# The seam between a macaron layer's first stage and its attention heads: mix, loads and maxima in another order

### What is the reference?

```python
x = x + 0.5 * ffn(layernorm(x))          # x: (4, 2048, 256), float32
x = x + attn(layernorm(x))               # 16 heads of 16
x = x + 0.5 * ffn(layernorm(x))

def ffn(x):
    x_prev = concatenate([zeros, x[:, :-1]], axis=1)
    xr = mu_r * x + (1 - mu_r) * x_prev
    xk = mu_k * x + (1 - mu_k) * x_prev
    return sigmoid(xr @ W_r.T) * (square(relu(xk @ W_k.T)) @ W_v.T)

def attn(x):
    q, k, v = split(x @ qkv_w.T + qkv_b)
    q, k = q * cos + rotate_half(q) * sin, k * cos + rotate_half(k) * sin
    return (softmax(q @ k.T * hd ** -0.5) @ v) @ proj_w.T + proj_b
```

### What does the change do?

- From step 8 of the first stage on, VectorE computes the whole mix of the next chunk (k and r) before it rotates the previous one; until then the r mix stayed between the cosine products.
- SyncE asks for head 1's keys at the head of the first stage's last step, ahead of the store of a low half.
- The low halves of chunk 14 are subtracted on GpSimd and not on VectorE.
- Five pairs of head 1's maxima come before head 0, where eight came; head 0's first three blocks carry three pairs each, where they carried two.
- The sines of the last chunk are added after the maxima of head 0's blocks 0 and 1, and ScalarE makes the last high halves in block 3, where it made them in block 1.

```diff
@@ -54,11 +54,16 @@
 AHEAD_UNITS = 16
+AHEAD_FIRST = 10
 def max_units(n, step):
+    if n == 0:
+        todo = [(1, u) for u in range(AHEAD_FIRST, UNITS)] + [(2, u) for u in range(AHEAD_UNITS)]
+        begin = 4 * step + 2 * min(step, 3)
+        return todo[begin:begin + (6 if step < 3 else 4)]
     todo = [(1, u) for u in range(AHEAD_UNITS, UNITS)] + [(2, u) for u in range(AHEAD_UNITS)]
...
@@ SyncE
             def step1(c):
+                if c == LAST:
+                    batch_stored(1)
+                    sp.wait_ge(f1.rps, 2 * LAST)
+                    for half in (0, TILE):
+                        load_keys(0, 1, half)
                 if 2 <= c < CHUNKS:
                     store_low(c - 2)
...
                 if c == LAST:
-                    batch_stored(1)
-                    sp.wait_ge(f1.rps, 2 * LAST)
-                    for half in (0, TILE):
-                        load_keys(0, 1, half)
                     sp.wait_ge(f1.kps, 2 * CHUNKS)
                     for half in (0, TILE):
                         load_queries(0, 1, half)
...
@@ GpSimd
-            def last_low_halves():
-                pool.wait_ge(high_s, 2 * CHUNKS)
-                pool.wait_ge(low_s, 2 * LAST)
+            def low_halves(c):
+                pool.wait_ge(high_s, 2 * c + 2)
+                pool.wait_ge(low_s, 2 * c)
                 for a in range(2):
-                    part = rot_last[:, a, :, :]
+                    part = rotated(c)[:, a, :, :]
                     nc.gpsimd.tensor_tensor(part.bitcast(F32R), part, high[:, 2 * a:2 * a + 2, :], ALU.subtract).then_inc(low_s, 1)
...
+                if c == CHUNKS:
+                    sine_products(c - 1, 0)
+                    low_halves(c - 2)
+                    sine_products(c - 1, 1)
+                    return
...
-            last_low_halves()
+            low_halves(LAST)
@@ ScalarE
             def high_halves(c, a):
                 act.wait_ge(rot_s, 2 * c + 1 + a)
+                if c == LAST:
+                    act.wait_ge(low_s, 2 * c)
...
-                    if n == 0 and s == 1:
+                    if n == 0 and s == 3:
                         high_halves(LAST, 0)
                         high_halves(LAST, 1)
@@ VectorE, rotate(c)
                     cosine_product(c, 2 * a)
                     cosine_product(c, 2 * a + 1)
-                    if a == 0 and has(c + 2):
+                    if a == 0 and c + 1 < EARLY_STEP:
                         mix_r(f1, c + 2)
                     early_maximum(c + 1, 1)
@@ VectorE, step1(c)
-                if has(c + 1):
-                    mix_k(f1, c + 1)
+                mix_k(f1, c + 1)
+                if c == 0 or c >= EARLY_STEP:
+                    mix_r(f1, c + 1)
                 if has(c - 1):
                     rotate(c - 1)
-                elif has(c + 1):
-                    mix_r(f1, c + 1)
@@ VectorE, last_steps
                 cosine_product(LAST, 1)
-                early_maximum(CHUNKS, 1)
-                low_halves(LAST - 1)
-                early_maximum(CHUNKS, 1)
+                early_maximum(CHUNKS, 2)
                 cosine_product(LAST, 2)
                 cosine_product(LAST, 3)
-                add_sines(LAST, 0)
-                maximum(1, 1, EARLY_PAIRS - PAIRS)
-                add_sines(LAST, 1)
-                for pair in range(EARLY_PAIRS - PAIRS + 1, AHEAD_UNITS // 2):
+                for pair in range(EARLY_PAIRS - PAIRS, AHEAD_FIRST // 2):
                     maximum(1, 1, pair)
@@ VectorE, head
+                    if n == 0 and s < 2:
+                        add_sines(LAST, s)
@@ TensorE
                     next_score(n, s, 2)
                     next_score(n, s, 3)
+                    if len(units) > 4:
+                        max_pair(of, u + 2)
-            max_pair(1, 2 * (EARLY_PAIRS - PAIRS))
-            for u in range(2 * (EARLY_PAIRS - PAIRS) + 2, AHEAD_UNITS, 2):
+            for u in range(2 * (EARLY_PAIRS - PAIRS), AHEAD_FIRST, 2):
                 max_pair(1, u)
             head_steps(head)
```

### Where does the old version spend its time?

How to read it: one execution, slowest core, us unless ns; L and a number is a source line. 1 busy time by engine, 2 the same in 40 slices (tenths; PEclk the granted TensorE clock), 3 DMA queues, 4 the chain that set the end, 5 groups by cost and what they waited for, 6 DMA issues and landing times.

```text
span 3355.8 us, 53416 instructions
## 1 busy us (share of the span) xinstructions
PE 3290.6 (98%) x20032; PEld 1506.8 (45%) x20032; DVE 2928.3 (87%) x3286; ACT 2555.4 (76%) x5849; POOL 555.6 (17%) x603
## 2 busy tenths in 40 slices
PE   8999989999999999999999999999999999999999
PEld 5655534444444444444444444444444444444477
DVE  7888788988888888898889888888888898888587
ACT  5655467888888888888888888888888888888743
POOL 3433321111111111111111111111111111111100
PEclk9999989999999999999999999999999999999999
DMA  6232321111111111111111111111111111110011
GB/s 203 107 121 101 105 96 52 41 41 42 42 43 42 42 43 41 42 43 42 42 43 42 42 43 42 42 43 42 42 42 42 42 42 42 41 42 11 8 45 51
DMA packets 196130, 177.82 MB, mean 53 GB/s; under 512 B 136608, under 2 KB 166560, under 8 KB 183328
## 3 DMA queue, kind: packets, MB, share of 16 engines
q1 hardware_dynamic: 194768, 173.56, 16.2%
q10 hardware_dynamic: 1104, 0.85, 0.1%
HBM read 121.84 MB, written 50.33 MB: 51 GB/s over the span
## 4 chain that ended last, share of the span: by engine, by line
PE 85%; DVE 10%; issue 3%; ACT 1%; POOL 0%; DMA 0%; SPq 0%; ACTq 0%; POOLq 0%; DVEq 0%
PE ps L1276 28%; PE ps L1304 27%; PE ps L1104 14%; DVE mx L905 7%; PE ps L1081 7%; PE ps L1157 3%; PE ps L1132 3%; PE ps L1317 2%; DVE oT L1032 1%; PE ps L1074 1%; PE ps L1311 1%; ACT probs L803 0%; PE ps L1239 0%; ACT xn L674 0%; DVE gate L894 0%
## 5 line engine op out<-in xcount | busy, mean ns | idle before, releaser
L905 DVE TENSOR_REDUCE mx<-ps 128x1 f32<-128x1024 f32 x2048 | 2405.0, 1217 | 292.6 <-PE ps L1104 292.1
L803 ACT ACTIVATE probs<-ps 128x512 f32<-128x512 f32 (+2 forms) x5120 | 2195.3, 517 | 348.6 <-PE ps L1276 342.1
L1276 PE MATMUL ps<-q_slot,k_slot 50*128 50x512 f32 (+2 forms) x5120 | 1541.4, 412 | 4.5 <-issue 2.0
L1276 PEld LDWEIGHTS ps<-q_slot,k_slot 50*128 50x128 f32 x5120 | 752.9, 184 | 1051.1 <-ACT probs L803 964.0
L1304 PE MATMUL ps<-probs,vsl 128*32 128x512 f32 x8192 | 1093.6, 606 | 0.5 <-ACT probs L803 0.5
L1104 PE MATMUL ps<-k_slot,q_slot 48*128 48x512 f32 x4096 | 1013.8, 441 | 25.1 <-DVE mx L905 14.2
L1104 PEld LDWEIGHTS ps<-k_slot,q_slot 48*128 48x128 f32 x4096 | 406.4, 185 | 237.4 <-DVE mx L905 201.9
L572 POOL TENSOR_TENSOR rowsum<-oT,minus_one 128x16 f32<-128x16 f32 x64 | 186.4, 2913 | 624.1 <-DVE oT L1032 624.1
L1304 PEld LDWEIGHTS ps<-probs,vsl 128*32 128x32 f32 x8192 | 161.2, 108 | 194.8 <-issue 189.3
L589 POOL TENSOR_TENSOR xres<-y_sb,xres 128x256 f32<-128x256 f32 x64 | 47.2, 738 | 745.2 <-ACT y_sb L777 745.2
L564 POOL CAST shift<-negmax 128x16 fp32r<-128x16 f32 x64 | 12.6, 196 | 951.2 <-DVE negmax L912 951.2
(11 more groups left out here) (70 smaller groups left out, 1598.7 us busy)
## 6 DMA issues: line engine op xcount, KB each, us to landing
q_slot<-qk_scr SPq DMA_DIRECT2D x128, 256.0 KB
k_slot<-qk_scr SPq DMA_DIRECT2D x128, 256.0 KB
qk_scr<-high SPq DMA_DIRECT2D x32, 512.0 KB, 4.8
q_slot<-qk_scr SPq DMA_DIRECT2D x128, 128.0 KB
k_slot<-qk_scr SPq DMA_DIRECT2D x128, 128.0 KB
qk_scr<-rot SPq DMA_DIRECT2D x30, 512.0 KB, 3.0
v_scr<-vout SPq DMA_DIRECT2D x16, 512.0 KB, 3.0
out<-xres SPq DMA_DIRECT2D x16, 512.0 KB, 2.9
```

Of the source, the lines that this page charges most:

```text
L803: nc.scalar.activation(to, bank(("score", n, s, j))[:, 0:QUERIES[j]], ACT.Exp, scale=SCALE).then_inc(exps, 1)
L905: nc.vector.tensor_reduce(mx[:, b % 2, pair // 2, pair % 2:pair % 2 + 1], m_ps[:, k:k + 2, :].rearrange("p a n -> p (a n)"), AX.X, ALU.max ...
L1276: nc.tensor.matmul(bank(("score", n, s, j))[:, 0:QUERIES[j]], k_slot[b][rows, s * P:(s + 1) * P].bitcast(F32R), q_slot[b][rows, PIECE_AT[j ...
```

### How long did it take before?

| | |
|---|---|
| median of 3 runs | 3359.8 us (3359.24 to 3360.12) |
| the profiled execution | 3358.89 us, span 3355.8 us, mean clock 0.996 |
| TensorE matmuls busy | 3290.6 us, 98% |
| VectorE busy | 2928.3 us, 87% |
| ScalarE busy | 2555.4 us, 76% |
| GpSimd busy | 555.6 us, 17% |
| one maximum (VectorE, 128 x 1024) | 1217 ns |
| 420 to 450 us: TensorE, VectorE busy; clock granted | 19.40 us, 21.49 us; 0.77 |
| 300 to 330 us: the same | 27.86 us, 26.48 us; 1.00 |

### What did the forecast say?

It took a nearly full TensorE waiting on VectorE's r mix in chunks, and the load wait before head 0, as limits. 8 + 7 + 1 = 16 us, 14 kept: 3346 us, range 3336 to 3353.

### Faster or slower?

About level: a run takes 0.47% less time than it did.

The changed kernel took 3343.47 us, the median of 5 runs (3340.76 to 3347.58), against 3359.8 us before. The ratio is 0.9953, with a 95% interval of 0.9939 to 0.9968: faster by 16.3 us, or by 11 to 20 us: half a per cent, with the interval clear of 1. The profiled execution took 3345.24 us, with a span of 3341.9 us.

What follows compares the result with a forecast made beforehand.

Steps and rivals of the forecast that it cites:

- The chunks: Chunks with maxima: mix ahead of the rotation ends a 1.52 us TensorE wait; net 1.2 us in each of seven, 8 us.
- the 2 us kept back: Whole sum: 14 of 16 us kept, since VectorE, over 85% busy, will become the next wait.
- The seam: Before head 0: asking for head 1's keys sooner removes 5.28 us of idle and some 1.9 us of slow clock, 7 us.
- the three pairs of maxima moved into head 0: Head 0's opening: close to neutral; each saves about 1.2 us before the head, lengthens a 2.55 us block by 1.1 to 1.2.
- the low halves on GpSimd: Seam before head 0: 2.97 us taken off VectorE, partly hidden before, so about 1 us gained.
- The sines and ScalarE's high halves: Head 0's blocks: the two sine additions move like the nearly neutral pairs; ScalarE's two high halves are only moved.
- The feared case: Head 0's first blocks: TensorE stays at the lower clock for ten blocks, 1.4 us each, chunks give nothing: 3366 us; slower 0.05.

### Why was the prediction right, and where one of its steps missed?

The prediction was 3346 us, range 3336 to 3353, faster with a chance of 0.82; the kernel took 3343.47 us, down from 3359.8 us. The cause of the gain is two waits of TensorE that ended: one for a maximum in each of six chunks, and one for head 1's loads. The kernel before with only the r mix computed ahead and head 1's keys asked for sooner ran at 0.996 times the kernel before (0.9945 to 0.9975), the full change at 0.9953 (0.9939 to 0.9968); the change without these two parts ran at 1.0003 (0.9993 to 1.0012).

**The chunks.** The prediction read that VectorE's r mix stood ahead of a maximum for which TensorE waited 1.52 us, put 0.3 us against it for a later cosine product, and summed 1.2 us over seven chunks to 8 us. Measured: the wait is gone and the cosine product costs TensorE 0.16 us at most, so a chunk got shorter by 1.3 to 1.6 us, in six chunks, 8.4 us. The size per chunk was a little low and the count one too high: the wait stood in six chunks, and the chunk ahead of them gained nothing (31.4 us before, 31.7 us after). That seven times 1.2 us came so near six times 1.4 us is luck. With the r mix put back alone the kernel took 3354.11 us, and the chunks 27.6 us instead of 26.2 us.

The prediction kept back 2 us of its sum because VectorE would become the next wait. The chain of waits after the change does run through VectorE in front of the projection:

```profile
312.94 1.24 DVE xr_odd L881
...
314.21 1.43 DVE xk L884 x2
...
315.66 0.61 DVE xr_odd L892
...
316.33 0.75 DVE xr_odd L892
317.07 0.67 DVE rot L939
...
317.79 3.70 PE ps L1166 x8
```

The mix and the cosine product now stand in front of TensorE's projection without a pause. But it costs TensorE little: of a chunk of 26.23 us it is busy for 25.45 us, where it was busy for 25.44 us of 27.58 us. Less than 0.8 us a chunk is left to gain there without taking work from TensorE. Whether the 2 us kept back were right can't be told, as the gain is known to 11 to 20 us.

**The seam.** The prediction took an idle of 5.28 us in front of head 1's first pair for a wait for loads, though the profile names no releaser, and added 1.9 us for the slower clock behind it: 7 us. Measured from the k product of the last chunk to head 0's first score: 46.45 us before, 39.06 us after, 7.4 us. With the keys asked for late alone, the idle came back as 5.40 us, the interval was 47.43 us and the kernel took 3351.06 us. Only the place of the request differs there, so the idle is the request's; that first request to first use took 25.1 to 25.3 us in all three kernels that asked late fits a wait for the loads, whose landing the profile does not show.

Behind the idle TensorE ran at the lower of its two clocks: the four matmuls there took 3.77 us, against 1.88 us for the same work shortly before, and the granted clock from 424.8 to 430 us was 0.58, where 1.2 GHz is 0.5 and 2.4 GHz is 1. Without the idle the four took 1.98 us. The Trainium skill, "TensorE: Matmul & The Clock Gate", section "What's actually happening", says that the throttled state is the default and activity releases it; by that rule, removing idle gives back more than the idle, and the trace agrees, with 1.8 us on these four matmuls.

**The step that missed: the rest of the change.** The prediction called the three pairs of maxima moved into head 0 nearly neutral: each would save a VectorE maximum of 1.2 us before the head and lengthen a block of 2.55 us by 1.1 to 1.2 us, since a block with a third maximum would be VectorE's. And it gave 1 us to the low halves on GpSimd. Both were mis-sized.

- The pairs made the opening of head 0, from its first score to its sixth group of value matmuls, shorter: 26.11 us with them in the blocks, 28.64 us with them put back before the head. With two pairs fewer ahead of it, the first group of value matmuls came 2.7 us sooner, about as forecast. The next two blocks, with a third pair each, did not give this back in full: they took 10.81 us against 9.28 us, 1.5 us more where 2.2 to 2.4 us were forecast. These were not blocks of 2.55 us. The first of them was VectorE's, as forecast, and paid 1.1 us (5.12 us against 3.98 us). The second ended with ScalarE's high half in both kernels, and the third pair hid behind it (5.69 us against 5.30 us). The chain of waits shows both, first of the changed kernel, then with the pairs put back:

```profile
431.82 1.24 DVE mx L918
433.10 0.80 PE ps L1113 x2
...
437.32 1.05 ACT high L723
```

```profile
437.33 1.05 ACT high L722
```

  The other 1.4 us of the shorter opening came in the two blocks behind these, which carry two pairs in both kernels: TensorE was back at its higher clock sooner (6.30 us at a granted clock of 0.73, against 7.68 us at 0.58). The forecast had no term for that; why the clock rose sooner is not shown.

- The gain did not reach the end. Put back before the head, the pairs left the time where it was (3342.51 us). In the two profiles the 2.5 us are returned between heads 1 and 2: a wait of 2.40 us and not 1.49 us, and 2.5 us more for the two blocks behind it at the lower clock. So the term came out as nothing in the time, as forecast, but not for the reason that was given: that is luck. From head 0's first score to the end of head 2 the kernel before took 144.08 us and the changed kernel 143.85 us. Whether the clock falls behind that wait was not the same in all profiles, so how regularly the gain is returned stays open.
- The low halves cost VectorE nothing in the seam: put back on it, the stretch from the last k product to head 0's first score was 39.06 us as after the change, and the time 3344.52 us. VectorE waits 3.27 us for TensorE at that place. So the 1 us forecast for them was nothing that shows. On GpSimd the two subtractions take 4.65 us, on VectorE 2.35 us undisturbed. The Trainium skill, "GPSIMD Engine Reference", section "3.1 Elementwise — side-by-side cycle accounting", gives a ratio of 1.96 for an addition of two tensors; this case shows 1.98 for its subtraction.

The sines and ScalarE's high halves that also moved into head 0 were forecast as neutral and were not put back on their own. With the pairs put back but these still moved, the opening took 28.64 us, and 28.33 us in the kernel before.

The feared case, ten blocks of head 0 at the lower clock for 1.4 us each, did not come with the change: its blocks were back at 2.55 us by the fifth. But it is no empty fear: with the r mix put back and the keys asked for late, in an otherwise changed kernel, the blocks were still near 3.9 us at the fifth and the opening took 29.50 us.

The two profiled executions differ by 13.7 us only, less than the medians. From head 2's end to head 60's, code that the change leaves alone, the kernel before took 2469.15 us and the changed kernel 2470.57 us. The length comes in two groups over all eight profiles, 2468.9 to 2469.2 us and 2470.4 to 2470.6 us, and every part of the change stands in both. The runs that name their chip go by it: the four kernels with one part put back, on one chip, are in the longer group, and the kernels with the two parts alone and without them, on another, in the shorter. So these 1.4 us are not put down to the change. Up to head 2's end the profile of the changed kernel is 15.4 us ahead: 7.8 us up to the last k product, 7.4 us in the seam, 0.2 us behind it.

### What carries over to other kernels?

An idle gap that ends in "issue" with no releaser, on an engine whose semaphores had all come in but for a load's, can be priced: look at how long it is from the request to the use, and ask for the data earlier by more than the gap. An engine that reduces for another should do the reduction that is waited for first and the work for the next stage after or before it, not in between. Price moved work in the blocks that receive it as they run there, at the clock they have, and look at the next wait behind them before counting the gain as time.

### What was not expected of the hardware?

TensorE's clock fell to its lower level behind short waits in some executions and not in others. Behind the wait for head 2's first scores it fell after 1.17 us of idle in the kernel with mix and keys alone (eight value matmuls in 1.86 us; granted clock from 519 to 525 us 0.72) and did not after 1.49 us in the kernel with the pairs put back before head 0 (1.07 us; 1.00 from 518 to 524 us). The kernel before varied little on one occasion (3359.24 to 3360.12 us over 5 runs) and more on others (3356.5 to 3362.49 us over 18, 3353.74 to 3361.04 us over 13), so effects of 2 us in the opening of a head cannot be told from single times here; the timeline's moments are steadier, as the stretch from the last k product to head 0's first score was 39.05 or 39.06 us in four kernels.
